# Attention stage: row-maximum pieces regrouped, GpSimd sums both chunks of a pair in one instruction, sums combined per half block, scratch fills issued by SyncE

### Which function is being tuned?

```python
q, k, v = ...                        # 4 query heads, 2 key/value heads, head width 32, N = 8192 tokens
scores = jnp.einsum('bhtd,bhsd->bhts', q, k) / jnp.sqrt(jnp.float32(HD))
scores = jnp.where(causal[None, None], scores, jnp.float32(-1e+30))
att = jax.nn.softmax(scores, axis=-1)
y = jnp.einsum('bhts,bhsd->bhtd', att, v).transpose(0, 2, 1, 3).reshape(Bx, Tx, Cx)
x = x + y @ wo.T
flat = _rmsnorm(x, ln2_w).reshape(-1, Cx)
probs = jax.nn.softmax(flat @ router_w.T, axis=-1)
tp, ti = jax.lax.top_k(probs, TOPK)  # then the experts
```

### What was edited?

Four things change in the attention stage.

- Pieces: they are dealt evenly over the pairs. The first two of a pair are made one right after the other, between the scores of its first chunk and those of its second; the rest of them come after the sums of the pair (`find_maxima(q, 1)`). Before, up to two came after the first score tile and up to two after the third.
- GpSimd adds both chunks of a pair with one instruction (1024 elements per partition) except in diagonal pairs, where the chunks have different widths. `probs` holds four pairs, as before.
- The sums are combined per half of a block, three pairs behind its end, instead of per block.
- The stores that clear scratch memory and the loads of `z` and `x1` are issued by SyncE. The stores come 2 to 4 at the start of each of blocks 1 to 8, instead of one per pair from the first pair on, and those into `parts` read a tile of zeros in rows of 2 KB instead of 512 B.

```diff
+        for q in range(start, end):
+            here = range((q - start) * pieces // (end - start), (q + 1 - start) * pieces // (end - start))
+            pieces_at[q, 0] = [(T, n) for n in here[:AT_ONCE]]        # AT_ONCE = 2
+            pieces_at[q, 1] = [(T, n) for n in here[AT_ONCE:]]
...
-    combined_at = [first_pair[R + 1] + 2 for R in range(LAST)]
+    combined_at = [q + 3 for q in sorted(closes_half)[:-1]]
...
+    FILLS = {1: 2, 2: 3, 3: 4, 4: 4, 5: 4, 6: 3, 7: 3, 8: 2}
...
             for q in range(PAIRS):
-                for i in range(2):
-                    add_chunk(q, i)
+                add_pair(q)
...
+            def add_pair(q):
...
+                totals, weights = chunk_sum[:, half % 2], probs[:, q % SLOTS, :, 0]
+                pool.wait_ge(ring_read, ring_at["scores", q, 1, 0] + 1)
...
+                        steps.then(nc.gpsimd.tensor_tensor(totals, totals, weights, ALU.add))
...
-                scores(q, 0, 0)
-                between(0)
-                scores(q, 0, 1)
-                scores(q, 1, 0)
-                between(1)
-                scores(q, 1, 1)
+                for kv in range(NKV):
+                    scores(q, 0, kv)
+                between()
+                for kv in range(NKV):
+                    scores(q, 1, kv)
...
                 if q + 1 < PAIRS:
-                    scores_of(q + 1, lambda slot: find_maxima(q, slot))
+                    scores_of(q + 1, lambda: find_maxima(q, 0))
...
                 add_weights(q)
+                find_maxima(q, 1)
...
+                if q == first_pair[T]:
+                    for _ in range(FILLS.get(T, 0)):
+                        fill_next()
```

More of the change, by code:

```diff
@@ L648, in attention_stage @@
     MAX_BUFFERS = NH // HEADS
-    MAX_SLOTS = NH // HEADS
-    CHUNKS = 8
+    AT_ONCE = 2
+    SLOTS = 4
     FILL_ROWS = 8
@@ L686, in attention_stage @@
         start, end = first_pair[T - 1], first_pair[T] - (3 if T > 2 else 2)
[L687 to L690, removed]
+        pieces = first_piece[T + 1] - first_piece[T]
+        for q in range(start, end):
+            here = range((q - start) * pieces // (end - start), (q + 1 - start) * pieces // (end - start))
+            pieces_at[q, 0] = [(T, n) for n in here[:AT_ONCE]]
+            pieces_at[q, 1] = [(T, n) for n in here[AT_ONCE:]]
         turned_at[T] = end
     MADE = 17
-    combined_at = [first_pair[R + 1] + 2 for R in range(LAST)]
+    combined_at = [q + 3 for q in sorted(closes_half)[:-1]]
     prepared_at, routed_at, scattered_at = [], [], []
@@ L739, in extras @@
                 yield "shift", T
-        for R in range(LAST):
-            if combined_at[R] == q:
-                yield "denominators", R
+        for half, at in enumerate(combined_at):
+            if at == q:
+                yield "denominators", half
         for R, offset in preparing(q):
@@ L766, in attention_stage, with together @@
             count_use(kind, n)
-    for kind in ("denominators", "project", "turn", "logits"):
+    count_use("denominators", 2 * LAST + 1)
+    for kind in ("project", "turn", "logits"):
         count_use(kind, LAST)
     count_use("places", len(batches) - 1)
+    def together(q):
+        return column(q, 0)[0] == column(q, 1)[0]
+    added, adds = [], 0
+    for q in range(PAIRS):
+        adds += 1 if together(q) else 3 if q in opens_half else 2
+        added.append(adds)
+    FILLS = {1: 2, 2: 3, 3: 4, 4: 4, 5: 4, 6: 3, 7: 3, 8: 2}
     with ExitStack() as ctx:
@@ L778, in attention_stage @@
         k_heads = sb("k_heads", [NH * HD, N], F16)
-        probs = sb("probs", [P, CHUNKS, NKV, NREP, HALF])
+        probs = sb("probs", [P, SLOTS, 2, NKV, NREP, HALF])
         chunk_sum = sb("chunk_sum", [P, 2, 2, NREP, HALF])
@@ L785, in attention_stage @@
         max_rows = sb("max_rows", [TILES, P], F16)
-        parity_sums = sb("parity_sums", [P, 2, BT])
+        parity_sums = sb("parity_sums", [P, 2, HALF])
         denominators = sb("denominators", [P, KEPT, BT])
@@ L790, in attention_stage @@
         empty_rows = sb("empty_rows", [P, SUB * ROW])
+        empty_part = sb("empty_part", [P, SUB * C])
         wo = sb("wo", [C, C])
@@ L831, in attention_stage @@
         pair_used = sem("pair_used")
-        chunk_added = sem("chunk_added")
+        pair_added = sem("pair_added")
         acc_copied = sem("acc_copied")
@@ L873, in place_shift @@
                              max_rows[:]).then_inc(shift_placed, 16)
-            sp.dma_start(k_heads[:, 0:2 * BT], dram["k_hi"][:, 0:2 * BT]).then_inc(keys_first, 16)
-            for T in range(QBUF):
-                if T:
-                    sp.wait_ge(queries_loaded, 64 * T)
-                load_queries(T)
[L880 to L885, removed]
@@ L886, in _, with fill_next @@
-            for T in range(1, NB - 1):
-                if T + 2 < NB:
+            fills = count()
+            def fill_next():
+                n = next(fills)
+                if n == 0:
+                    sp.wait_ge(tables_set, 3)
+                if n < SLOT_FILLS:
+                    sp.dma_start(dram["slots"][n * FILLED:(n + 1) * FILLED, :].rearrange(
+                        "(p r s) c -> p r (s c)", r=FILL_ROWS, s=SUB),
+                        empty_rows[:].unsqueeze(1).to_broadcast([P, FILL_ROWS, SUB * ROW])).then_inc(slots_emptied, 16)
+                elif n == SLOT_FILLS:
+                    sp.dma_start(dram["slots"][NE * N:, :].rearrange("(p s) c -> p (s c)", s=SUB), empty_rows[:]
+                                 ).then_inc(slots_emptied, 16)
+                else:
+                    chain, at = divmod(n - SLOT_FILLS - 1, PART_FILLS)
+                    sp.dma_start(dram[f"parts{chain}"][at * FILLED:(at + 1) * FILLED, :].rearrange(
+                        "(p r s) c -> p r (s c)", r=FILL_ROWS, s=SUB),
+                        empty_part[:].unsqueeze(1).to_broadcast([P, FILL_ROWS, SUB * C])).then_inc(parts_emptied, 16)
@@ new lines, in load_block @@
+            def load_block(R):
+                if R:
+                    sp.wait_ge(x2_ready, R)
+                    sp.wait_ge(residual_ready, R)
+                for tile, name in ((z_in, "z"), (x1_in, "x1")):
+                    sp.dma_start(tile[:], dram[name][R].rearrange("p s c -> p (s c)")).then_inc(block_loaded, 16)
+            sp.dma_start(k_heads[:, 0:2 * BT], dram["k_hi"][:, 0:2 * BT]).then_inc(keys_first, 16)
+            load_queries(0)
+            for name in SMALL:
+                sp.dma_start(SMALL[name][:], dram[name]).then_inc(small_in, 16)
@@ L888, in _ @@
+            sp.dma_start(k_heads[:, 2 * BT:], dram["k_hi"][:, 2 * BT:]).then_inc(keys_rest, 16)
+            place_shift(0)
+            for T in range(1, QBUF):
+                sp.wait_ge(queries_loaded, 64 * T)
+                load_queries(T)
+            for q in range(PAIRS):
+                T = pairs[q][0]
+                if q == first_pair[T] and 1 <= T and T + 2 < NB:
                     sp.wait_ge(pair_used, first_pair[T])
@@ L890, in _ @@
                     load_queries(T + 2)
-                place_shift(T + 1)
+                if q == first_pair[T]:
+                    for _ in range(FILLS.get(T, 0)):
+                        fill_next()
+                for R, at in enumerate((*prepared_at, PAIRS - 6)):
+                    if q == at + 4:
+                        load_block(R)
+                if T + 1 < NB and q == turned_at[T + 1]:
+                    place_shift(T + 1)
             sp.wait_ge(shift_placed, 16 * NB)
@@ L901, in _ @@
         def _(pool):
[L902 to L913, removed]
-                else:
-                    pool.wait_ge(chunk_added, chunk)
-                    nc.gpsimd.tensor_tensor(total[:, :, lo:], total[:, :, lo:], weights, ALU.add
-                                            ).then_inc(chunk_added, 1)
+            steps = Steps(pool, pair_added, 0)
+            def add_pair(q):
+                half = 2 * pairs[q][0] + pairs[q][1]
+                totals, weights = chunk_sum[:, half % 2], probs[:, q % SLOTS, :, 0]
+                pool.wait_ge(ring_read, ring_at["scores", q, 1, 0] + 1)
+                if q in opens_half and half >= 2:
+                    pool.wait_ge(ring_read, ring_at["denominators", half - 2] + 1)
+                if together(q):
+                    if q in opens_half:
+                        steps.then(nc.gpsimd.tensor_copy(totals, weights))
+                    else:
+                        steps.then(nc.gpsimd.tensor_tensor(totals, totals, weights, ALU.add))
+                else:
+                    lo, _ = column(q, 1)
+                    later, after = totals[:, 1, :, lo:], weights[:, 1, :, lo:]
+                    if q in opens_half:
+                        steps.then(nc.gpsimd.tensor_copy(totals[:, 0], weights[:, 0]))
+                        steps.then(nc.gpsimd.memset(totals[:, 1, :, 0:lo], 0.0))
+                        steps.then(nc.gpsimd.tensor_copy(later, after))
+                    else:
```

(61 more changed lines are left out.)

### What did one profiled run look like?

How to read it: one execution, slowest core, us unless ns; L and a number is a source line. 1 busy time by engine, 2 the same in 40 slices (tenths; PEclk the granted TensorE clock), 3 DMA queues, 4 the chain that set the end, 5 groups by cost and what they waited for, 6 DMA issues and landing times. The chain is left out here.

```text
span 3957.4 us, 58665 instructions
## 1 busy us (share of the span) xinstructions
PE 3236.3 (82%) x22129; PEld 1387.4 (35%) x22129; DVE 2559.3 (65%) x2736; ACT 1467.4 (37%) x2811; POOL 1786.7 (45%) x1573
## 2 busy tenths in 40 slices
PE   2588888997678947788899899999999999956990
PEld 1344434443333412233333333333333333323650
DVE  8888876744443444578777876676877684315773
ACT  0000000000000003356556666666666666744660
POOL 0000000002111113466788678777688868963553
PEclk8788999998889967799999999999999999978995
DMA  9898875775555728700000000000000000002226
GB/s 375 353 389 357 332 288 235 311 283 218 215 220 220 277 63 307 244 17 7 23 21 19 7 14 21 12 7 12 1 19 11 12 1 15 4 32 74 75 67 218
DMA packets 187919, 532.06 MB, mean 134 GB/s; under 512 B 19953, under 2 KB 92410, under 8 KB 142726
## 3 DMA queue, kind: packets, MB, share of 16 engines
q1 hardware_dynamic: 87128, 413.83, 26.9%
q10 hardware_dynamic: 87312, 90.98, 6.9%
q0 software_dynamic: 13200, 23.50, 1.9%
HBM read 434.70 MB, written 92.15 MB: 133 GB/s over the span
## 5 line engine op out<-in xcount | busy, mean ns | idle before, releaser
L1157 DVE TENSOR_REDUCE unit_max<-ps_max 128x2 f32<-128x1024 f32 (+1 forms) x1088 | 1223.2, 1172 | 501.9 <-PE ps_max L1377 281.3
L916 POOL TENSOR_TENSOR chunk_sum<-chunk_sum,probs 128x512 f32<-128x512 f32 (+1 forms) x1024 | 1286.2, 1256 | 523.4 <-ACT probs L1026 437.1
L1026 ACT ACTIVATE probs<-ps_ring 128x512 f32<-128x512 f32 x2112 | 1140.4, 592 | 668.6 <-PE ps_ring L1395 584.4
L537 PE MATMUL ps_gather<-ring,keep_attended 128*128 128x512 f32 x1688 | 802.5, 633 | 139.9 <-DMA ring<-in_adj 121.3
L1395 PE MATMUL ps_ring<-q_stack,keep_shared 97*128 97x512 f16 x2112 | 726.8, 389 | 67.4 <-ACT probs L1026 44.1
L1410 PE MATMUL ps_acc<-probs,keep_shared 128*32 128x256 f32 (+1 forms) x8448 | 577.0, 392 | 0.0
L537 PEld LDWEIGHTS ps_gather<-ring,keep_attended 128*128 128x128 f32 x1688 | 337.9, 205 | 549.7 <-issue 549.7
L1377 PE MATMUL ps_max<-k_heads,q_heads 32*128 32x512 f16 (+3 forms) x2176 | 380.3, 384 | 170.0 <-DVE unit_max L1157 143.1
L352 DVE TENSOR_TENSOR work<-work,ring 128x2048 f32<-128x2048 f32 x195 | 446.6, 2290 | 34.7 <-DMA ring<-in_adj 30.9
L322 POOL DMA_DIRECT2D scratch_lower<-lower x13 | 7.3, 559 | 807.4 <-ACT lower L460 807.4
L1395 PEld LDWEIGHTS ps_ring<-q_stack,keep_shared 97*128 97x128 f16 x2112 | 172.4, 98 | 521.6 <-issue 318.6
(11 more groups left out here) (233 smaller groups left out, 2623.7 us busy)
## 6 DMA issues: line engine op xcount, KB each, us to landing
ring<-in_adj SPq DMA_DIRECT2D x302, 1024.0 KB, 13.9
keep_shared<-in_adj SPq DMA_DIRECT2D x45, 1024.0 KB, 11.0
scratch_slots<-empty_rows ACTq DMA_DIRECT2D x16, 2080.0 KB, 8.9
scratch_parts<-empty_rows ACTq DMA_DIRECT2D x8, 2048.0 KB, 10.9
moe_parts<-scratch_parts SPq DMA_DIRECT2D x64, 256.0 KB, 4.7
moe_x_rows<-scratch_slots SPq DMA_DIRECT2D x39, 260.0 KB, 2.7
x_in<-in_x SPq DMA_DIRECT2D x16, 256.0 KB, 13.0
x_in<-in_x ACTq DMA_DIRECT2D x16, 256.0 KB, 4.1
```

The source lines that it names most:

```text
L537: last = nc.tensor.matmul(bank[:], support[:, s * SUB + c, :], tile_of[g, is_again][:, c * BT:(c + 1) * BT], start=(first and c == 0), sto ...
L916: nc.gpsimd.tensor_tensor(total[:, :, lo:], total[:, :, lo:], weights, ALU.add).then_inc(chunk_added, 1)
L1026: nc.scalar.activation(probs[:, chunk % CHUNKS, kv, :, lo:], halves(bank)[:, :, lo:], ACT.Exp, scale=SCALE).then_inc(ring_read, 1)
L1157: nc.vector.tensor_reduce(unit_max[:, heads * HEADS:(heads + 1) * HEADS, s, unit], ps_max[:, base:base + HEADS, 0:width], AX_X, ALU.max).t ...
```

### How long did it take before?

| what | before |
|---|---|
| median time, us (lowest, highest) | 3950.24 (3948.5, 3951.12) |
| the profiled execution's own time; its span, us | 3959.22; 3957.4 |
| busy in the span, PE / DVE / ACT / POOL | 82% / 65% / 37% / 45% |
| 2300 to 2500 us: PE / DVE / ACT / POOL busy, us of 200 | 187.08 / 146.74 / 123.51 / 166.67 |
| 2300 to 2500 us: matmuls into `ps_acc`; mean granted TensorE clock | 1315; 1.00 |
| 3300 to 3400 us: matmuls into `ps_acc` in 100 us | 777 |
| 1500 to 1700 us: mean busy share of the DMA engines; granted clock | 0.74; 0.78 |
| 1700 to 1900 us: the same | 0.05; 0.99 |

### Faster or slower?

The edit saved 3.0% of the run time.

The changed kernel takes 3829.7 us (median, 3826.77 to 3833.28) against 3949.37 us, a ratio of 0.9697 with a 95% interval of 0.9681 to 0.9714: 119.7 us less. The traced executions have spans of 3825.0 and 3957.4 us; that of the kernel before took 3959.22 us, 10 us above its median, so the traces lie 132 us apart.

The account below looks back on a forecast made before the run. No engine is full in attention; TensorE and VectorE take turns. About 140 us in blocks 4 to 14 less 25, perhaps 5 in the last block, 15 in the first and 0 to 2 from combining: about 137 us, so 3815 us, range 3755 to 3880.

Parts of the forecast that it names:

- A two-piece pair falls to 2.9 us, set by the bare pair of 2.83 us: Attention, pairs with two pieces: both pieces fall into the ring wait, so 3.26 us becomes about 2.9, 0.36 us less.
- A three-piece pair falls from 4.11 to 3.8 us: Attention, pairs with three pieces: the third is made behind the sums while VectorE reduces the second, 0.3 us less.
- Blocks 4 to 14 give 140 us, less 25: Attention, blocks 4 to 14: 429 pairs at 0.33 us, less 25 us for reciprocals, routing and the ends of blocks.
- Fewer stores meet the loads in the first blocks: 15 us: First blocks: fewer stores that clear scratch memory meet the loads, for a gain of 15 us.
- GpSimd's longer instruction keeps it from becoming the limit, and may give 5 us in the last block: GpSimd's addition in attention: about 2.37 us for 1024 elements against 2.55 for two instructions; perhaps 5 us in the last block.
- Combining by halves gives 0 to 2 us: Attention's sums, combined per half of a block: a gain of nothing to 2 us.
- The other side: TensorE in order stalls at the pieces and the scores come late: Attention: TensorE stalls at second and third pieces; at 0.1 us more per pair, about 3995 us; chance of slower 0.07.

Follow-up runs that it names:

- the sums alone: The kernel before with only GpSimd adding both chunks of a pair in one instruction, its coarser waits and sums combined per half: 3995.7 us, ratio 1.0127.

### Why was the prediction right, and where its steps missed?

The change made the kernel 120 us faster (3829.7 us against 3949.37). The main cause is the regrouping of the pieces, TensorE's score products (512 keys of two heads for 128 tokens) that VectorE reduces to maxima and of which two or three fall on most pairs of chunks: made alone it gave about 86 us (ratio 0.9775), of it 71.9 us in blocks 4 to 14, where two pieces side by side fill one slot of TensorE (four matmuls in 0.40 us) where two slots of 0.32 us stood before. The second cause is that the stores left ScalarE's queue: with stores and loads moved alone the kernel took 3921.85 us (0.9914), and with the stores alone moved, at their old pace, 3934.74 (0.9953).

The forecast was 3815 us, with 3755 to 3880 as its range. Its sum came out close, but by terms that missed in opposite ways: 47 us too much in blocks 4 to 14, 37 us too little in the first blocks. That the total came within 15 us is luck.

- *A two-piece pair falls to 2.9 us, set by the bare pair of 2.83 us.* Right: 2.92 us instead of 3.26. With the pieces regrouped alone it is 2.84 us, and in both kernels it is what a pair without pieces takes in the last block (2.92 and 2.83 us).
- *A three-piece pair falls from 4.11 to 3.8 us.* This step failed. It takes 4.01 us. The forecast had the third piece made while VectorE is still on the second, and so it is; but 0.43 us from the first matmul of the pieces to the first reduction (2532.22 to 2532.65 us in the changed kernel) and three reductions of about 1.17 us make 3.96 us before the second piece of the next pair finds a free place in `ps_max`, and TensorE, in order, makes the scores behind it as late. With the reductions off the diagonal cut to half the keys (0.65 us each) the same pair took 3.47 us and the whole kernel, in one execution, 3692.02 us.
- *Blocks 4 to 14 give 140 us, less 25.* They gave 68.1 us. The mean of both kinds was put at 0.33 us a pair; 0.34 was true for two pieces and 0.10 for three. Of plain pairs there are 170 and 126, so by the medians the two-piece pairs bring about 58 us and the three-piece pairs about 13.
- *Fewer stores meet the loads in the first blocks: 15 us.* The term was far too small and its mechanism incomplete: blocks 1 to 3 took 51.7 us less. ScalarE, which makes every exponential, was held up to 8.17 us by issuing a load behind its own stores, TensorE stood 7.32 us for it, and the mean granted clock of the stretch was 0.79, against 0.93 after. With the stores merely issued by SyncE, as many and as early, the three blocks took 26.3 us less although the DMA engines were busy 82% of the time; with the loads moved too and all of it spread, 33.5 us less. The pieces alone gave 9.9 us there. That the stores into `parts` now go in rows of 2 KB was in none of the single runs, so its share is open.
- *GpSimd's longer instruction keeps it from becoming the limit, and may give 5 us in the last block.* It takes 2356 ns, as forecast (2.37 us), and the last block gained 0.6 us. It wasn't needed for the pace: with the two short instructions kept and the pieces regrouped, the two-piece pair took 2.84 us, less than the 2.92 with the long one. Alone, with the combining by halves, this part made the kernel slower, 3995.7 us against 3953.52 (ratio 1.0127), a cost that the forecast didn't have. Beside the other two little of that is seen: their ratios multiplied, 0.9914 x 0.9775 = 0.9691, against 0.9697 for the whole change, and VectorE's busy time in blocks 4 to 14 rose by 10.7 us there (1224.1 to 1234.8) instead of by 35.8. Why the loss is so much smaller there wasn't shown.
- *Combining by halves gives 0 to 2 us.* The part of the kernel behind the last block is 6.1 us shorter with the whole change and 10.6 us with the sums alone, where kernels that left it as it was differ by up to 5.0 us; in blocks 4 to 14 of the kernel with the sums alone the doubled number of combinings takes about 12 us.
- *The other side: TensorE in order stalls at the pieces and the scores come late.* That stall is there, 0.47 us ahead of the piece at 2536.31 us in the changed kernel's trace, but it belongs to three-piece pairs, and they are still 0.10 us shorter than before.

### What carries over to other kernels?

When work for a slow consumer is dealt into an in-order engine's stream, price the pair with the most pieces by the chain of making the pieces, reducing them and waiting for the next free buffer, and not by the engine's busy time: here the two-piece pairs had most of the gain. Don't leave bulk stores on the queue of an engine that also computes for everyone; look for long issues on its queue and for idle time whose releaser is "issue". And time each part of a change alone: one of these three costs 1.3% by itself, and nearly none of it beside the other two.

### What did the runs show of the hardware?

- An issue on ScalarE's queue took 8.17 us behind earlier stores of 2 MB on the same queue, and 0.33 us when such stores were on SyncE's, with the DMA engines busy 0.82 of the stretch. Behind stores on SyncE's queue the load of the same tile took 6.76 us to issue.
- VectorE's operation on 16 elements in SBUF took up to 2361 ns beside GpSimd's instructions of 2360 ns, and 793 at most beside those of 1.27 us; its reductions from PSUM stayed at 1219 ns. With the longer instructions, 34 of VectorE's operations outside the reductions and reciprocals took over 1.3 us between 1500 and 3300 us, and each ended 0.02 to 0.15 us after one of GpSimd's.
- Four matmuls of 32 rows, each on the rows of another head and into another bank of PSUM, took 0.39 to 0.40 us together, as two did (0.39).
- TensorE's score tile took 0.61 us instead of 0.39 in a stretch of 34.2 us with a granted clock of 0.50 (1.2 GHz), in and at the edge of which it stood 7.32 us and 2.94 us; over blocks 1 to 3 the granted clock was 0.79 with these stalls and 0.93 without them.
